# Column pairs kept together in the staging and answer buffers of an expert layer's last stage

## What was changed

Both buffers get the column pair as an outer dimension, then the expert index (`stage`) or the group (`answers`), and the two columns of a pair innermost. ScalarE's copy writes in that order, the transpose reads and writes steps of two elements, and the sums read 128 pairs, 64 elements apart. Sizes, instructions, their number and their order stay.

```diff
-        answers = sb("answers", [P, 2, GB, HW])
-
-        w2_raw = answers[:, :, :, :].rearrange("p h n d -> p (h n d)").rearrange("p (q j t f) -> p q j t f", q=4, j=NJ, t=YT)
-        stage = sb("stage", [P, 2, NJ, QW])
+        answers = sb("answers", [P, 2, HW // 2, GB, 2])
+
+        w2_raw = answers[:, :, :, :, :].rearrange("p h d n e -> p (h d n e)").rearrange("p (q j t f) -> p q j t f", q=4, j=NJ, t=YT)
+        stage = sb("stage", [P, 2, QW // 2, NJ, 2])
...
-                            act.activation(stage[:, q % 2, g * JG:(g + 1) * JG, :], ps[:, g % RING, :].rearrange("p (j d) -> p j d", j=JG),
+                            act.activation(stage[:, q % 2, :, g * JG:(g + 1) * JG, :].rearrange("p d j e -> p j d e"),
+                                           ps[:, g % RING, :].rearrange("p (j d e) -> p j d e", j=JG, e=2),
                                            ACT.Copy).then_inc(staged, 1)
...
-                    at = slice(q % 2 * QW, q % 2 * QW + QW)
-                    dve.transpose(answers[:, q // 2, :, at].rearrange("p n d -> p d n"),
-                                  stage[:, q % 2, :, :].rearrange("p j d -> p d j")).then_inc(turned, 1)
+                    at = slice(q % 2 * QW // 2, (q % 2 + 1) * QW // 2)
+                    dve.transpose(answers[:, q // 2, at, :, :].rearrange("p d n e -> p d e n"),
+                                  stage[:, q % 2, :, :, :].rearrange("p d j e -> p d e j")).then_inc(turned, 1)
...
                                 mm = pe.matmul(acc[g * G:(g + 1) * G, :], who[:, g * G:(g + 1) * G].bitcast(F32),
-                                               answers[:, h, t * (P // G) + g, :], start=False, stop=True)
+                                               answers[:, h, :, t * (P // G) + g, :], start=False, stop=True)
```

## The computation

```python
inner = jax.nn.relu(jnp.einsum('bnesd,esdf->bnesf', permuted, W1) + b1)
result_permuted = jnp.einsum('bnesf,esdf->bnesd', inner, W2) + b2
result = jnp.einsum('bnesd,bntes->bntd', result_permuted, perm)
...
x = x + jnp.tanh(g_ffn[0]) * _L0_ffn_ref(_layernorm(x, axis=-1), ...)
```

## Where the time went without the edit

| what | value |
|---|---|
| time, median of 3 runs | 1970.12 us (1967.09 to 1971.77) |
| span of the profiled execution | 1970.2 us |
| TensorE busy | 1836.2 us (93%) |
| VectorE busy | 1271.6 us (65%) |
| ScalarE busy | 736.1 us (37%) |
| chain that ended last: VectorE's `answers` transposes, line 1340 | 6% of the span |

### Its profile

One profiled execution on the slowest core, in us unless ns is written; L12 is line 12 of the kernel. 1 busy time (PEld: TensorE's weight loads), 2 busy tenths in 40 slices (PEclk: granted clock), 3 DMA queues, 4 the chain that ended last, 5 costly groups with the idle time before them and its releaser, 6 DMA issues. The chain is left out here.

```text
span 1970.2 us, 42752 instructions
## 1 busy us (share of the span) xinstructions
PE 1836.2 (93%) x16576; PEld 1625.4 (82%) x16576; DVE 1271.6 (65%) x2088; ACT 736.1 (37%) x1459; POOL 507.3 (26%) x545
## 2 busy tenths in 40 slices
PE   8999999999999999999999999994798858999997
PEld 6889999999999999999999989983677656777775
DVE  4666666666766666676666666743243378777776
ACT  2333433343434343443344333421243422343342
POOL 0242223322332233222422242313143011111110
PEclk9999999999999999999999999996899979999998
DMA  5122322232123222322222122107822292333333
GB/s 187 51 75 94 107 70 68 89 106 79 68 85 105 84 68 81 104 89 68 78 101 96 68 74 96 64 19 205 225 65 65 63 208 68 89 105 94 103 95 116
DMA packets 173460, 185.98 MB, mean 94 GB/s; under 512 B 42656, under 2 KB 137376, under 8 KB 169248
## 3 DMA queue, kind: packets, MB, share of 16 engines
q1 hardware_dynamic: 173376, 184.74, 31.2%
HBM read 135.16 MB, written 49.55 MB: 94 GB/s over the span
## 5 line engine op out<-in xcount | busy, mean ns | idle before, releaser
L479 POOL TENSOR_TENSOR ctxL<-ctx_raw,ctxH 125x512 fp32r<-125x512 f32 x192 | 253.5, 1355 | 36.6 <-ACT ctxH L567 36.6
L1340 DVE STREAM_TRANSPOSE answers<-stage 128x4096 f32<-128x4096 f32 x28 | 230.1, 8329 | 17.7 <-ACT stage L1304 17.6
L1385 PE MATMUL ps_down<-w2T,hidden_wide 128*128 128x128 f32 x1792 | 211.8, 282 | 30.7 <-DVE w2T L1321 21.3
L1385 PEld LDWEIGHTS ps_down<-w2T,hidden_wide 128*128 128x128 f32 x1792 | 208.6, 197 | 36.8 <-DVE w2T L1321 23.9
L727 PE MATMUL ps<-probsTL,ctxH 125*128 125x224 f32 x768 | 216.4, 282 | 0.0
L1304 ACT ACTIVATE stage<-ps_down 128x512 f32<-128x512 f32 x224 | 132.2, 597 | 213.6 <-PE ps_down L1385 199.1
L729 PE MATMUL ps<-probsTH,ctxH 125*128 125x224 f32 x768 | 210.8, 274 | 0.0
L728 PE MATMUL ps<-probsTH,ctxL 125*128 125x224 f32 x768 | 210.1, 274 | 0.0
L495 ACT ACTIVATE probs<-ps,exp_shift 128x750 f32<-128x750 f32 x64 | 56.7, 886 | 403.8 <-DVE exp_shift L600 403.8
L472 POOL TENSOR_TENSOR x<-x,out_bias_row 128x512 f32<-128x512 f32 x64 | 81.2, 1290 | 452.1 <-DMA x<-in_x 444.0
L727 PE MATMUL ps<-ctxTL,atH 128*96 128x376 f32 (+1 forms) x512 | 172.6, 337 | 0.9 <-DVE x L637 0.9
(11 more groups left out here) (140 smaller groups left out, 4150.2 us busy)
## 6 DMA issues: line engine op xcount, KB each, us to landing
ctx_raw<-in_ctx SPq DMA_DIRECT2D x32, 1500.0 KB
x_pairs<-x_scratch SPq DMA_DIRECT2D x56, 256.0 KB, 3.4
out<-x_pairs SPq DMA_DIRECT2D x56, 256.0 KB, 2.5
tok<-halves_scratch SPq DMA_DIRECT2D x3, 3584.0 KB, 28.8
xn<-in_x SPq DMA_DIRECT2D x32, 256.0 KB, 3.2
x<-in_x SPq DMA_DIRECT2D x32, 256.0 KB, 4.3
x_scratch<-x SPq DMA_DIRECT2D x32, 256.0 KB, 2.0
halves_scratch<-token_halves SPq DMA_DIRECT2D x32, 256.0 KB, 2.9
```

What stands on the lines that cost most here:

```text
L479: pool.tensor_tensor(ctxL[:, c, :], ctx_raw[1 - par][:, c, :], ctxH[:, c, :].bitcast(F32), ALU.subtract).then_inc(ctx_low, 1)
L1340: dve.transpose(answers[:, q // 2, :, at].rearrange("p n d -> p d n"), stage[:, q % 2, :, :].rearrange("p j d -> p d j")).then_inc(turned, 1)
L1385: mm = pe.matmul(ps[:, g % RING, i * QW:(i + 1) * QW], wide[:, j, :, :].rearrange("p r n -> p (r n)"), w2T[:, j, q * QW:(q + 1) * QW], sta ...
```

## A guess before measuring

The prediction took TensorE to bound the last stage, with waits for VectorE's transposes. Closing them was to save 20 us in steady blocks and another 10 us at start and end, with nothing added for reading pairs: 1940 us, range 1924 to 1990.

## On the chip

New time over old: 0.9822, so faster.

The changed kernel takes 1935.4 us (median of 4 runs, 1933.17 to 1938.65), against 1970.94 us before in the same series: a ratio of 0.9822, 95% interval 0.9805 to 0.984. The profiled execution after has a span of 1935.4 us, 34.8 us less than before. The forecast was 1940 us.

What follows compares the result with a forecast made beforehand.

Steps and rivals of the forecast that it cites:

- TensorE sets the pace and waits about 1.83 us for the second transpose of each half: Last stage: 7.28 us of down products cover part of the transpose, then TensorE idles 1.83 us; such waits total 28.7 us.
- The hops, not the transposing, cost the time: VectorE's transpose: hops of 512 bytes reading, 1 KB writing make it 2.03 ns per element; without them 4.5 to 6.5 us.
- small steps inside one short line: Transpose after the change: both sides step eight bytes inside one 256-byte line, expected cheaper, 4.5 to 6.5 us.
- TensorE's read in pairs streams as before: Sums over the answers: moving operand read as pairs 256 bytes apart, 896 records, 76.4 us in all, expected no slower.
- 20 us from the steady blocks: Last stage, steady blocks: 11 waits of about 1.85 us before the sums close, saving 20 us.
- 10 us at the start and the end: Two transposes ahead of the first sums and three ahead of the last adds get shorter, estimated to save another 10 us.
- The strongest way to be slower: Eight-byte steps no cheaper than hops: transpose 10.2 us, 2 us more in 14 waits, about 2000 us; slower overall 0.29.
- ScalarE has room for writing pairs: ScalarE's copy, writing two elements then hopping: 597 ns before against 910 ns per piece of down products, 300 ns to spare.

## Afterwards

### Why the prediction was right in its time, and wrong in one step

The main cause of the outcome: VectorE's transpose of a quarter fell from 8.33 to 4.53 us, so that TensorE's sums over the experts no longer wait for it. With the new layout but the sums reading contiguous elements, so that the transpose was as fast without slower sums, the kernel took 1919.9 us, 49.6 us less than before. With a 3.86 us reduction put ahead of each fast transpose it took 1985.7 us, 16.2 us more than before, and TensorE's waits of 29.3 us were back. The read in pairs takes 15.5 of the 49.6 us back. That leaves 34.1 us; the 35.5 us of the change were measured in another series, in which the kernel before took 1.4 us longer.

Below, a half block is one run of 128 down products with the sums behind it. Its sums make eight outputs, each with eight matmul records over the answers.

- *TensorE sets the pace and waits about 1.83 us for the second transpose of each half; under 6.5 us of transpose the wait closes.* Right. After, the idle time ahead of the sums is 0.0. With only the staging buffer in pairs the transpose takes 7.41 us, still above the bound, and a wait of about 1.1 us per half remains.
- *The hops, not the transposing, cost the time; 4.5 to 6.5 us after.* Right, at the lower end. The reason named beside it, small steps inside one short line, was too wide: with runs of four columns, 16-byte steps in lines of 512 bytes, the transpose took 7.67 us. It is the step of eight bytes. The Trainium skill (SBUF — State Buffer, Specifications (TRN2)) has lines of 16 bytes, of which two hits are wanted for the full rate. VectorE's two measurements agree: steps of 8 bytes, two words of such a line, 1.11 ns per element, and steps of 16 bytes, one word of it, 1.87 ns. TensorE's read does not follow it: pairs, also two words of such a line, were slower, as the next point has it.
- *TensorE's read in pairs streams as before.* Wrong, and the step that failed: the sum put its cost at nothing. Eight records of an output went from 0.64 to 0.77 us, 0.13 us in each of 112 outputs, about 15 us; reading contiguously in the same layout they took 0.64 us again and the kernel was 15.5 us faster.
- *20 us from the steady blocks, 10 us at the start and the end.* The sum, 30 us, lies near the 34.8 us of the two profiled executions only because misses cancel, which is luck. Ten half blocks gave 15.5 us instead of 20. Before, seven of them took 24.37 to 24.70 us, 24.51 on average; after, all ten take 23.37. In one of 24.38 us the first of the sums starts 2.07 us later behind the down products than after, 1.83 us of it idle time, and the slower sums take 1.06 us of that back. At 24.51 - 23.37 = 1.14 us each, ten give 11.4 us. The other 4.1 us is clock, which the sum left out: the remaining three half blocks took 25.8 to 26.0 us before, with a granted clock of 0.57, 0.53 and 0.61 over 3.5 or 4 us behind their waits; after, all ten run at full clock. The first block and the end gave 19.2 us instead of 10: 4.9 us ahead of the first long run of products (1.8 us of it from before the stage's first product, where the two kernels do the same work), 8.8 us at the first wait of 8 us, with a clock of 0.51 over 4 us behind it, and 5.5 us at the end.
- *The strongest way to be slower, steps of eight bytes no cheaper than hops, 2.5 ns per element, about 2000 us.* It did not come: 1.11 ns. With steps of 16 bytes the transpose does stay near the price of the hops, 1.87 ns against 2.03.
- *ScalarE has room for writing pairs.* Right: 625 instead of 597 ns, below the 910 ns of down products behind each of its pieces.

What stays open is why TensorE reads pairs more slowly. Runs of 16 bytes with the same spread over the buffer cost it nothing at the full clock (0.64 us for the eight records, as for contiguous reads), so the length of the run counts; whether one product at a time, instead of four side by side, would be slowed too was not tried.

### What to carry to other kernels

When a buffer is written by one engine, transposed by a second and read by a third, a layout has a price for each of them: here steps of eight bytes nearly halve the transpose, while runs of eight bytes cost the matmul's read 0.13 us in each output and runs of sixteen cost nothing. Price every reader and writer, and fix both sides of the transpose, since one hopping side alone added 76% or 82% of what two added. Where an engine waits a little in every round, see what the clock does behind the wait before taking its length for the gain: here 4.1 of the 15.5 us in the steady blocks were clock.

### What the runs showed of the hardware that was not expected

- At the lower clock the read in pairs costs nothing: behind a wait the eight records take 1.08 us with pairs (first line, from the kernel with a reduction put ahead of each transpose) and 1.08 us with contiguous reads (second line, from the kernel before). At the full clock they take 0.77 and 0.64 us. So the pairs look like a limit of the read's rate in time rather than cycles added to each record; that is argued from these numbers and not shown.

```profile
1739.76 1.08 PE L1411 MATMUL ps_down<-answers,permR 128*32 128x256 f32 x8
...
1689.17 1.08 PE L1408 MATMUL ps_down<-answers,permR 128*32 128x256 f32 x8
```

- A transpose costs 1.11 ns per element with steps of eight bytes on both sides, 1.81 to 1.87 with one hopping side and 2.03 with two: the prices of read and write add only in part.
